# Cross attention and an FP4 feed-forward on eight cores: fp32 score products over 17 partitions in four row groups instead of fp16 stacks built through HBM, plain fp32 feed-forward products instead of split ones, and new orders on every engine

## The chip, the cores and the metric

The kernel runs on the 8 cores of one Trainium2 chip (two dies of four cores). Each core takes 4 of the 32 batch entries and the cores exchange nothing. The metric is the device time of one execution in microseconds on the slowest core; lower is better. Engines: PE (TensorE, with its weight loads shown apart as PEld), DVE (VectorE), ACT (ScalarE), POOL (GpSimd), SP (SyncE, which here issues every DMA).

## The reference

```python
# x (32,100,256), ctx (32,361,256), mask (32,1,100,361) all zero; 16 heads of 16 channels
def attention(q, ctx, mask, wo, bias):
    scores = einsum('bhqd,bhkd->bhqk', heads(q), heads(ctx)) + mask      # keys = values = ctx
    a = einsum('bhqk,bhkd->bhqd', softmax(scores), heads(ctx))
    return relu(merge(a) @ wo.T + bias)
def fp4(v):                                  # blocks of 16 along the last dim
    scale = maximum(max(abs(block)) / 6, 1e-12)
    return GRID[searchsorted(MID, abs(v / scale))] * sign(v) * scale
def ffn(x):                                  # I = 704
    h = silu(fp4(x) @ fp4(w_gate).T) * (fp4(x) @ fp4(w_up).T)
    return fp4(h) @ fp4(w_down).T
x = x + attention(layernorm(x), ctx, mask, wo, bias)
x = x + ffn(layernorm(x))
```

## The kernel before

A core works through 4 batch entries (b = 0 to 3) of 100 rows. Every engine runs one list of steps written out by hand, one call per line; semaphores tie the lists together. What an engine does next is therefore fixed by its list, and a step that waits holds all that stands behind it on that engine.

**Maxima.** For each b and head h, `max_scores(b, h)` on PE multiplies 100 queries by 361 keys into one of three PSUM banks (`MAX_BANKS`), and `read_max(b, h)` on DVE (L759) reduces it to a negated row maximum: 64 such pairs. In b = 0 the product takes the fp16 high parts of queries and keys straight from `q_hi` and `k_hi` (L1204). In b = 1 to 3 it takes them from `query_stack` and `key_stack` (L1199), in which a pair of heads has 96 partitions: three groups of 32 rows that hold high and low fp16 parts. They make one 96-row fp16 product stand for high by high, high by low and low by high.

**How the stacks are made.** ACT rounds keys and queries to fp16 (`high_keys`, `high_queries`), POOL and DVE form the rests (`low_keys`, `low_queries`), SP writes all four to HBM (`spill_keys`, `spill_queries`, L246) and reads them back in the stacked layout (`stack_keys`, `stack_queries`, L249). `stack_max` puts the turned maxima of a batch entry in a 97th row.

**Scores.** `scores(b, n)` for n = 0 to 11 (three tiles of keys times four pairs of head pairs) is two fp16 products over 97 rows, 128 keys by 200 (L1230), into one of two PSUM banks; `exponentials(b, n)` on ACT (L546) takes the exponential of 128x400 into SBUF. `attend(b, kt)` (L1128) is 16 fp32 products of 128 keys by 17 columns (16 channels and a one, which gives the sum of the weights) in four column groups. `sum_rows`, `turn_reciprocals`, `normalize_att`, `project` (L1084, L1095, L772, L1105) end the attention.

**Weights.** Three pieces (gate, up, down) are quantized on DVE, POOL and ACT in passes over 128x1536 elements, written as two fp32r parts, high and low, and turned by PE in 24 groups (`turn_weights`, L1076), each copied out by ACT (`w_copy`, L568).

**Feed-forward.** Unit u = 0 to 7 is half of the 704 columns of one b. `gate_up(u)` and `down(b, part)` use `split_product` (L1136): three fp32r products for each that the mathematics has, 12 of 352 columns in `gate_up`, 9 of 256 in `down`. Between them `take_silu` on ACT, `value_h`, `maxima`, `invert`, `round_of`, `grid_of` on DVE, `take_ratio` and `dequantize` on POOL, `magic` on ACT quantize h; `turn_h` (L1169) turns it and `high_h`, `low_h` (L593, L854) split it.

PE reads a flag that says whether the mask is zero and then runs one of two copies of its list. Here it is zero: the second copy is run, which lies behind the first in the program.

Of the kernel before, what the change touches and what calls it, by code (L numbers as in the profile page):

```python
# [5 lines left out]
F32 = mybir.dt.float32  # L13
F32R = mybir.dt.float32r
# [13 lines left out]
HALVES = D // P  # L28
JS = 4
# [14 lines left out]
PAIRS = H // 2  # L44


SPLIT_ROWS = 3 * PAIR
STACKS = 3
# [4 lines left out]
F16_MAX = 65504.0  # L53
# [5 lines left out]

RAISED = -(1.0 + 2.0 ** -22)  # L60

SCALE_TOP = -(1 << 14)

BANK = 512
MISC, ATT, SCORE, MAXB, TURN = 0, 1, 2, 4, 7
MAX_BANKS = 3


def xattn_ffn(nc, x, keys_t, values, mask, wo_t_in, w_gate, w_up, w_down, key_rows, query_rows, out):
    stack = ExitStack()  # L70
    with stack:
# [6 lines left out]

        ident = sb("ident", [P, P])
        ident_r = sb("ident_r", [P, P], F32R)  # L80
        head_mask = sb("head_mask", [P, 2])
        ones = sb("ones", [STACKS * PAIRS, L], F16)
        neg_half = sb("neg_half", [P, B])
        eps = sb("eps", [P, B])
        least = sb("least", [P, 1])
        minus_least = sb("minus_least", [P, 1])

# [6 lines left out]
        key_t = [sb(f"key_t{b}", [P, HALVES, L]) for b in range(B)]  # L94
        k_hi = [sb(f"k_hi{i}", [P, HALVES, L], F16) for i in range(2)]
        k_lo = [sb(f"k_lo{i}", [P, HALVES, L], F16) for i in range(2)]
        key_stack = sb("key_stack", [SPLIT_ROWS + 1, STACKS, PAIRS, L], F16)
# [5 lines left out]
        q_norm = sb("q_norm", [S, B, D])  # L103
        q_hi = [sb(f"q_hi{i}", [P, HALVES, 2, S], F16) for i in range(2)]
        q_lo = [sb(f"q_lo{i}", [P, HALVES, 2, S], F16) for i in range(2)]
        query_stack = sb("query_stack", [SPLIT_ROWS + 1, STACKS, PAIRS, 2, S], F16)
        neg_max = [sb(f"neg_max{i}", [S, H]) for i in range(2)]
        neg_max_t = [sb(f"neg_max_t{b}", [H, S]) for b in range(B)]
        neg_max_t16 = [sb(f"neg_max_t16{b}", [H, S], F16) for b in range(B)]
        probs = [sb(f"probs{kt}", [P, JS, GS, S]) for kt in range(KT)]  # L110
# [5 lines left out]

# [3 lines left out]
        w_part = [sb(f"w_part_{k}", [P, max(w_n)], F32R) for k in ("hi", "lo")]  # L120
        w_scale, w_inv, w_top = ([sb(f"w_{k}{i}", [P, n // QB]) for i, n in enumerate(w_n)] for k in ("scale", "inv", "top"))
        w_low = w_scale
        mask_abs = w_g[0][0:S, 0:B * L]
        wgu = [sb(f"wgu_{k}", [P, HALVES, 2 * INTER], F32R) for k in ("hi", "lo")]
        wd = [sb(f"wd_{k}", [P, len(DOWN_TILES), D], F32R) for k in ("hi", "lo")]

# [5 lines left out]
        f_shift = sb("f_shift", [S, B])  # L132
        widths = {"x": D, "h": PART}
# [13 lines left out]

        x_t = [[sb(f"x_{k}{i}", [P, HALVES, S], F32R) for k in ("hi", "lo")] for i in range(slots["x"])]
        h_t = [[over[:, i * PT * S:(i + 1) * PT * S].rearrange("p (k q) -> p k q", k=PT) for over in w_part] for i in range(slots["h"])]
        y_out = q_norm  # L150

        psum = stack.enter_context(nc.psum_tensor("psum", [P, 8, BANK], F32))
        flat = psum[:, :, :].rearrange("p b n -> p (b n)")
        q_turn = psum[:, MISC, 0:HALVES * S]
        max_turn = psum[0:H, MISC, 200:200 + S]
        x_turn = psum[:, MISC, 304:304 + HALVES * S]
        flag_turn = psum[0:1, MISC, 304:304 + S]
        down_bank = psum[0:S, MISC, 0:D]
# [7 lines left out]
        gate = [psum[0:S, g, 0:PART] for g, _ in SETS]  # L166
        up = [psum[0:S, u, 0:PART] for _, u in SETS]

# [20 lines left out]
        def by_block(ap, parts=P):  # L189
            return ap.rearrange("p (b k) -> p b k", k=QB)  # L190
# [1285 lines left out]
```

## Time and profile before

| | us |
|---|---|
| time, median of 3 runs | 146.83 (145.37 to 148.54) |
| span of the profiled execution, slowest core (core 2) | 142.0 |
| spans of the 8 cores | 134.7 to 142.0 |
| PE busy | 102.6 (72%) |
| DVE busy | 95.5 (67%) |
| ACT busy | 73.0 (51%) |
| POOL busy | 70.8 (50%) |

The span runs from a core's first to its last recorded instruction. No separate time is given for the profiled execution; its span lies 4.8 us under the median of the timed runs, so 4.8 us is what lies around the span. Busy time of PE is a union of modelled records and overstates how hard it works; starts of neighbouring records give the real pace.

### The profile page before, as it was taken

The numbers are of one execution on the slowest core, as the hardware profiler recorded it, in microseconds if no ns is written. First come the engines' busy times: TensorE is split into PE (matmuls) and PEld (weight loads), VectorE is DVE, ScalarE is ACT, GpSimd is POOL, SyncE is SP. The second block draws the span as 40 slices with busy tenths as digits, with TensorE's granted clock in tenths as the row PEclk, the third lists the DMA queues.
The fourth block names the chain that finished last, engine by engine and source line by source line (L and its number), as shares of the span: only waits on it lengthen the run. The fifth ranks groups of instructions, "written<-read, shape, count | busy, mean of one in ns | idle before, by whom it ended". The sixth has DMA issues, their size and how long they took to land.

```text
span 142.0 us, 2766 instructions; the slowest of 8 cores (134.7 to 142.0 us)
## 1 busy us (share of the span) xinstructions
PE 102.6 (72%) x1021; PEld 77.7 (55%) x1021; DVE 95.5 (67%) x208; ACT 73.0 (51%) x145; POOL 70.8 (50%) x85
## 2 busy tenths in 40 slices
PE   0002367500797279999999799999998997798992
PEld 0001122100354248778777377677997887797781
DVE  2516689950697016573649998818899989999921
ACT  3046349294085034554434889795683456644310
POOL 3032972993049980009408301200977868999500
PEclk9999999999999999999999999999999999999999
DMA  2999687889268992348103000000000000000110
GB/s 67 260 317 332 206 245 175 185 188 197 78 153 126 192 239 85 136 125 162 24 0 123 0 5 0 1 5 0 5 2 5 0 0 5 0 5 7 30 49 29
DMA packets 11999, 13.35 MB, mean 94 GB/s; under 512 B 4104, under 2 KB 10448, under 8 KB 11984
## 3 DMA queue, kind: packets, MB, share of 16 engines
q1 hardware_dynamic: 11984, 13.14, 37.2%
q8 instruction: 10, 0.16, 0.5%
q14 instruction: 5, 0.04, 0.1%
HBM read 10.40 MB, written 2.71 MB: 92 GB/s over the span
## 4 chain that ended last, share of the span: by engine, by line
PE 33%; DMA 24%; DVE 16%; issue 8%; SPq 6%; POOL 5%; ACT 5%; ACTq 0%; POOLq 0%
DMA key_stack<-key_rows 10%; DMA key_t<-in_keys_t 7%; PE psum L1136 6%; PE psum L1230 5%; PE psum L1128 5%; PE psum L1199 5%; DMA query_rows<-q_lo 4%; DMA key_rows<-k_lo 4%; PE psum L1076 3%; DVE w_raw L808 3%; PE psum L1105 3%; DVE w_g L814 3%; SPq L249 2%; PE psum L1084 2%; DVE neg_max L759 2%
## 5 line engine op out<-in xcount | busy, mean ns | idle before, releaser
L759 DVE TENSOR_REDUCE neg_max<-psum 100x1 f32<-100x361 f32 x64 | 30.5, 521 | 19.6 <-PE psum L1199 18.0
L546 ACT ACTIVATE probs<-psum 128x400 f32<-128x400 f32 (+1 forms) x48 | 22.7, 505 | 17.5 <-PE psum L1230 17.1
L1199 PE MATMUL psum<-key_stack,query_stack 96*100 96x361 f16 x48 | 19.6, 457 | 10.5 <-DMA key_stack<-key_rows 9.7
L1230 PE MATMUL psum<-query_stack,key_stack 97*128 97x200 f16 (+1 forms) x96 | 18.1, 301 | 0.9 <-ACT probs L546 0.4
L418 POOL TENSOR_TENSOR w_part_hi<-w_g,w_top 128x1536 fp32r<-128x1536 f32 (+1 forms) x3 | 8.2, 2738 | 18.6 <-DVE w_g L802 18.6
L1199 PEld LDWEIGHTS psum<-key_stack,query_stack 96*100 96x100 f16 x48 | 7.5, 166 | 15.0 <-DMA key_stack<-key_rows 10.4
L1128 PE MATMUL psum<-probs,val_ones 128*17 128x100 f32 (+1 forms) x384 | 12.5, 280 | 3.5 <-issue 3.5
L1230 PEld LDWEIGHTS psum<-query_stack,key_stack 97*128 97x128 f16 (+1 forms) x96 | 10.7, 130 | 6.2 <-issue 2.1
L1128 PEld LDWEIGHTS psum<-probs,val_ones 128*17 128x17 f32 (+1 forms) x384 | 9.3, 108 | 5.4 <-issue 4.4
L1204 PE MATMUL psum<-k_hi,q_hi 32*100 32x361 f16 x16 | 7.1, 527 | 6.3 <-issue 4.5
L1136 PE MATMUL psum<-wgu_hi,x_hi 128*100 128x352 f32 x32 | 10.9, 340 | 0.0
L1136 PE MATMUL psum<-wgu_lo,x_hi 128*100 128x352 f32 x32 | 10.3, 323 | 0.0
L1136 PE MATMUL psum<-wgu_hi,x_lo 128*100 128x352 f32 x32 | 10.3, 323 | 0.0
L385 POOL TENSOR_TENSOR w_raw<-w_raw,w_inv 128x1536 f32<-128x1536 f32 (+1 forms) x3 | 8.2, 2733 | 2.2 <-DVE w_inv L788 2.2
L426 POOL TENSOR_TENSOR x_ratio<-x_val,x_inv 100x256 f32<-100x256 f32 x4 | 2.5, 624 | 12.2 <-DVE x_inv L834 12.2
L1105 PE MATMUL psum<-wo_t,att_raw 128*100 128x256 f32 x32 | 8.2, 402 | 0.0
L418 POOL TENSOR_TENSOR w_part_lo<-w_g,w_scale 128x1536 fp32r<-128x1536 f32 (+1 forms) x3 | 8.2, 2739 | 0.0
L568 ACT CAST wgu_hi<-psum 128x512 fp32r<-128x512 f32 (+1 forms) x8 | 3.6, 455 | 8.9 <-PE psum L1076 8.7
L1048 PE MATMUL psum<-ident,mask_sum 100*1 100x100 f32 x1 | 0.3, 324 | 10.8 <-ACT w_g L597 10.8
L1204 PEld LDWEIGHTS psum<-k_hi,q_hi 32*100 32x100 f16 x16 | 2.3, 162 | 10.3 <-DVE neg_max L759 5.3
L435 POOL TENSOR_TENSOR w_g<-w_g,h_scale 100x352 f32<-100x352 f32 x8 | 6.5, 814 | 2.7 <-DVE w_g L814 2.7
L1076 PE MATMUL psum<-ident_r,w_part_lo 128*128 128x128 f32 (+2 forms) x36 | 6.8, 295 | 1.3 <-ACT wd_lo L568 0.8
(106 smaller groups left out, 263.2 us busy)
## 6 DMA issues: line engine op xcount, KB each, us to landing
key_stack<-key_rows SPq DMA_DIRECT2D x12, 180.5 KB, 5.1
val_ones<-in_values SPq DMA_DIRECT2D x4, 408.0 KB, 5.7
key_t<-in_keys_t SPq DMA_DIRECT2D x4, 361.0 KB, 9.5
query_stack<-query_rows SPq DMA_DIRECT2D x12, 100.0 KB, 4.0
w_raw<-in_w_gate SPq DMA_DIRECT2D x1, 768.0 KB, 9.6
w_raw<-in_w_up SPq DMA_DIRECT2D x1, 768.0 KB, 11.3
key_rows<-k_hi SPq DMA_DIRECT2D x4, 180.5 KB, 5.2
key_rows<-k_lo SPq DMA_DIRECT2D x4, 180.5 KB, 5.8
```

What stands on the lines that cost most here:

```text
L385: nc.gpsimd.tensor_tensor(by_block(w_raw[i][:, :]), by_block(w_raw[i][:, :]), per_block(w_inv[i][:, :], P, w_n[i]), ALU.mult).then_inc(s[" ...
L418: nc.gpsimd.tensor_tensor(by_block(w_part[k][:, 0:w_n[i]]), by_block(w_g[i][:, :]), per_block((w_top, w_low)[k][i][:, :], P, w_n[i]), ALU. ...
L435: nc.gpsimd.tensor_tensor(by_block(deq[k][i][:, :]), by_block(grid[k][i][:, :]), per_block(scale[k][i][:, :], S, widths[k]), ALU.mult).the ...
L546: nc.scalar.activation(probs[kt][0:rows, j, :, :].rearrange("p g q -> p (g q)"), psum[0:rows, SCORE + n % 2, 0:GS * S], ACT.Exp).then_inc( ...
L759: nc.vector.tensor_reduce(neg_max[b % 2][:, h:h + 1], psum[0:S, MAXB + (H * b + h) % MAX_BANKS, 0:L], AX.X, ALU.max, negate=True).then_inc ...
L1076: last = nc.tensor.transpose(turn_bank(rows, BANK).bitcast(F32R)[:, col:col + cols], src, ident_r[0:cols, 0:cols])
L1105: last = nc.tensor.matmul(proj_bank, att[b][:, g, :], wo_t[:, g, :], start=(g == 0), stop=(g == GS - 1))
L1128: last = nc.tensor.matmul(att_bank[PAIR * j:PAIR * j + VW, g * S:(g + 1) * S], val_ones[b][0:rows, kt, h * VW:(h + 1) * VW], probs[kt][0:r ...
L1136: product = nc.tensor.matmul(dst, lhs(l, k), rhs(r, k), start=(first and i == 0), stop=(last and i == len(terms) - 1))
L1199: last = nc.tensor.matmul(dst, query_stack[0:SPLIT_ROWS, b % STACKS, a, c, :], key_stack[0:SPLIT_ROWS, b % STACKS, a, :], start=True, stop ...
L1204: last = nc.tensor.matmul(dst, q_hi[0][rows, half, c, :], k_hi[0][rows, half, :], start=True, stop=not masked)
L1230: last = nc.tensor.matmul(dst, key_stack[0:used, b % STACKS, a, n0:n0 + rows], query_stack[0:used, b % STACKS, a, :, :].rearrange("p c q - ...
```

## The change

- **Maxima.** The product takes 16 partitions of one fp16 rounding of queries and keys (`q16`, `key16`); it only has to come near the maximum. Two PSUM banks instead of three. In b = 0 a product of ones (`fill`, 128 rows, 361 columns) runs before each, and 20 of them run at the start.
- **Scores.** `score(b, n, g)` is one plain fp32 product: 17 partitions of a row group (16 channels and a row of ones against the negated maximum), 128 keys by 100. A unit is four of them instead of two fp16 products of 200. They are interleaved: two of unit n-1 between two of unit n, so that neighbours differ in row group and in bank. Three score banks.
- **No stacks.** Keys arrive already laid out with 32 partitions for each row group, padded: 722 KB for each b instead of 361. All spills and stacks are gone. The queries are turned twice, once for the maxima, once with the maxima beside them (`turn_with_maxima`).
- **Feed-forward.** `gate_up` has 4 plain fp32 products instead of 12 fp32r, `down` 3 instead of 9. Weights are turned once instead of twice (12 groups); `low_x` and `low_h` are gone.
- **Weights on ACT and DVE.** Two of three ACT passes for each piece become one DVE pass (`w_magic`).
- **PE's two copies** change places: the copy for a zero mask comes first.
- Loads, and the lists of all engines, have a new order. The last-placed key piece of b = 0 and the queries of b = 1 to 3 are loads of their own.

The core of the diff:

```diff
-MISC, ATT, SCORE, MAXB, TURN = 0, 1, 2, 4, 7
-MAX_BANKS = 3
+MISC, ATT, SCORE, MAXB, TURN = 0, 1, 2, 5, 7
+SCORE_BANKS = 3
+MAX_BANKS = 2
+PROBS = 6
...
-                    for half in range(HALVES):
-                        a = half * JS + j
-                        dst = psum[0:rows, SCORE + n % 2, half * 2 * S:(half + 1) * 2 * S]
-                        last = nc.tensor.matmul(dst, key_stack[0:used, b % STACKS, a, n0:n0 + rows],
-                                                query_stack[0:used, b % STACKS, a, :, :].rearrange("p c q -> p (c q)"),
+                    used = slice(PAIR * j, PAIR * j + VW)
+                    last = nc.tensor.matmul(dst, key_t[b][used, g, n0:n0 + rows], q_max[b % 2][used, g, :],
+                                            start=(g == 0), stop=not masked, skip_group_check=True)
...
+                    for i in range(GS // 2):
+                        if n:
+                            last = score(b, n - 1, GS // 2 + i)
+                        if n < UNITS:
+                            score(b, n, i)
...
-                    split_product(dst[u % len(SETS)], lambda l, k: x_t[b % slots["x"]][l][:, k, :], lambda r, k: wgu[r][:, k, cols],
-                                  range(HALVES)).then_inc(s[done], 1)
+                    for k in range(HALVES):
+                        last = nc.tensor.matmul(dst[u], x_t[b % slots["x"]][:, k, :], wgu[:, k, cols], start=(k == 0), stop=(k == HALVES - 1))
+                    last.then_inc(s[done], 1)
...
-                nc.scalar.activation(w_g[i][:, :], w_g[i][:, :], ACT.Relu, bias=minus_least[:, :]).then_inc(s["w_above"], 1)
-                nc.scalar.activation(w_g[i][:, :], w_g[i][:, :], ACT.Identity, bias=least[:, :]).then_inc(s["w_magic"], 1)
+                nc.vector.tensor_scalar(w_g[i][:, :], w_g[i][:, :], LEAST, None, ALU.max).then_inc(s["w_magic"], 1)
...
+            def fill(bank, count, cols=L):
+
+                for _ in range(count):
+                    nc.tensor.matmul(psum[:, bank, 0:cols], ones[:, 0:P], ones[:, 0:cols], start=True, stop=True)
```

The loads. On SP's queue, from the start of the program, before:

```order
L238 DMA x_in<-in_x 100x4x256
L235 DMA mask_t<-in_mask 100x4x361
L232 DMA w_raw<-in_w_gate 128x1536
L286 DMA key_stack<-ones 1x24x361
L226 DMA key_t<-in_keys_t 128x722 x2
L232 DMA w_raw<-in_w_up 128x1536
L226 DMA key_t<-in_keys_t 128x722
L246 DMA query_rows_1<-q_lo 128x400
```

and after (`key_t` 128x722 is half of the keys of b = 0, 128x1444 all keys of one b):

```order
L210 DMA x_in<-in_x 100x256
L206 DMA mask_t<-in_mask 100x4x361
L197 DMA key_t<-in_keys_t 128x722
L203 DMA w_raw<-in_w_down 128x1408
L210 DMA x_in<-in_x 100x3x256
L203 DMA w_raw<-in_w_up 128x1536
L200 DMA val_ones<-in_values 128x816
L197 DMA key_t<-in_keys_t 128x1444
L197 DMA key_t<-in_keys_t 128x722
L197 DMA key_t<-in_keys_t 128x1444 x2
L203 DMA w_raw<-in_w_gate 128x1536
```

The second half of the keys of b = 0 now stands behind the down and up weights, three entries' queries, the values of b = 0 and the keys of b = 2; the keys of b = 1 stand two loads further back.

On PE, from the first maxima of b = 1 on, in the copy for a zero mask, before (L1199 maxima, L1062 turned maxima, L1230 scores of b = 0, L1076 weights):

```order
L1199 MATMUL psum<-key_stack,query_stack 100x361 x2
L1062 MATMUL psum<-ident,neg_max 16x100
L1199 MATMUL psum<-key_stack,query_stack 100x361 x4
L1230 MATMUL psum<-query_stack,key_stack 128x200 x4
L1199 MATMUL psum<-key_stack,query_stack 100x361 x2
L1230 MATMUL psum<-query_stack,key_stack 128x200 x4
```

and after (L955 maxima, L826 the queries turned with their maxima, L966 scores):

```order
L955 MATMUL psum<-key_1,q_1 100x361
L826 MATMUL psum<-ident,q_pad 128x100 x4
L955 MATMUL psum<-key_1,q_1 100x361 x5
L966 MATMUL psum<-q_max,key_t 128x100 x2
L955 MATMUL psum<-key_1,q_1 100x361
L966 MATMUL psum<-q_max,key_t 128x100 x4
L955 MATMUL psum<-key_1,q_1 100x361
L966 MATMUL psum<-q_max,key_t 128x100 x4
```

One unit of scores now stands between two maxima, and each has four products instead of two.

On ACT, in the last batch entry's exponentials, before (L587 is the silu of a feed-forward unit, L575 a quantizing pass):

```order
L546 ACTIVATE probs<-psum 128x400 x2
L546 ACTIVATE probs<-psum 105x400
L575 ACTIVATE x_grid<-x_ratio 100x256
L546 ACTIVATE probs<-psum 105x400 x3
L587 ACT_TABLE_LOAD
L587 ACTIVATE w_raw<-psum 100x352
```

and after (L412 exponentials, L447 silu, L428 copies of turned weights):

```order
L412 ACTIVATE probs<-psum 128x400
L447 ACT_TABLE_LOAD
L447 ACTIVATE w_raw<-psum 100x352
L428 COPY wd<-psum 128x512
L412 ACT_TABLE_LOAD
L412 ACTIVATE probs<-psum 128x400 x2
L428 COPY wd<-psum 96x256
L447 ACT_TABLE_LOAD
L447 ACTIVATE w_raw<-psum 100x352
L412 ACT_TABLE_LOAD
L412 ACTIVATE probs<-psum 128x400 x2
```

Two units of the feed-forward are now taken among the exponentials, and the function table is changed five times in the program instead of once.

## Rows read from the trace of the kernel before

**Rows 1.** The page, busy tenths and GB/s in 40 slices of 3.55 us.

```profile
PE   0002367500797279999999799999998997798992
DVE  2516689950697016573649998818899989999921
GB/s 67 260 317 332 206 245 175 185 188 197 78 153 126 192 239 85 136 125 162 24 0 123 0 5 0 1 5 0 5 2 5 0 0 5 0 5 7 30 49 29
```

**Rows 2.** Who waited for whom: us in total, times, longest.

```profile
PE psum L1199 <- DMA key_stack<-key_rows: 9.7, 2, 8.7
```

**Rows 3.** PE's timeline: start us, us, line, operation, shapes, count, idle before.

```profile
16.68 0.80 PE L1204 MATMUL psum<-k_hi,q_hi 32*100 32x361 f16 x2 [4.52 <-issue]
...
36.04 0.84 PE L1199 MATMUL psum<-key_stack,query_stack 96*100 96x361 f16 x2 [8.65 <-DMA key_stack<-key_rows]
...
62.16 1.54 PE L1128 MATMUL psum<-probs,val_ones 105*17 105x100 f32 x32
...
88.99 0.36 PE L1199 MATMUL psum<-key_stack,query_stack 96*100 96x361 f16 x1
```

**Rows 4.** PE's timeline from 93 us, one step after another.

```profile
93.76 0.81 PE L1084 MATMUL psum<-ident,att_raw 128*100 128x4 f32 x8
94.43 0.66 PE L1230 MATMUL psum<-query_stack,key_stack 97*128 97x200 f16 x4
95.02 0.89 PE L1095 MATMUL psum<-ident,att_rec 100*32 100x100 f32 x32
95.85 0.52 PE L1230 MATMUL psum<-query_stack,key_stack 97*128 97x200 f16 x4
96.30 0.88 PE L1128 MATMUL psum<-probs,val_ones 128*17 128x100 f32 x32
97.11 0.52 PE L1230 MATMUL psum<-query_stack,key_stack 97*128 97x200 f16 x4
97.46 1.89 PE L1105 MATMUL psum<-wo_t,att_raw 128*100 128x256 f32 x8
99.19 0.51 PE L1230 MATMUL psum<-query_stack,key_stack 97*105 97x200 f16 x4
```

**Rows 5.** PE's timeline, a `gate_up` and what follows it.

```profile
114.70 0.40 PE L1136 MATMUL psum<-wgu_hi,x_hi 128*100 128x352 f32 x1
...
116.71 0.28 PE L1076 MATMUL psum<-ident_r,w_part_hi 128*96 128x128 f32 x2
```

**Rows 6.** The last pieces of the chain that ended last: start us, us, what.

```profile
136.97 2.37 PE psum L1136 x18
139.37 0.42 DVE q_norm L858
```

**Rows 7.** Core 0, stretches of 4 us: busy of PE, PEld, DVE, ACT, POOL, PEclk, DMA, GB/s.

```profile
68.00:72.00 4.00, 4.00 (x105) 3.15 (x101) 3.61 (x7) 2.04 (x6) 2.83 (x3) 1.00 0.36 109
76.00:80.00 4.00, 4.00 (x24) 3.00 (x26) 2.33 (x6) 2.12 (x6) 0.00 (x0) 0.50 0.02 4
```

**Rows 8.** Core 2's timeline, ACT and DVE.

```profile
12.32 0.79 ACT L511 CAST k_hi<-key_t 128x722 f16<-128x722 f32 x1 [1.14 <-DMA key_t<-in_keys_t]
...
24.96 2.72 DVE L759 TENSOR_REDUCE neg_max<-psum 100x1 f32<-100x361 f32 x6
27.60 1.61 DVE L784 TENSOR_REDUCE w_scale<-w_raw 128x88 f32<-128x1408 f32 x1
...
102.75 1.28 ACT L587 ACT_TABLE_LOAD   x1
104.05 0.46 ACT L587 ACTIVATE w_raw<-psum 100x352 f32<-100x352 f32 x1
```

**Rows 9.** Groups by line and shape: busy us, mean ns, idle before.

```profile
L546 ACT ACTIVATE probs<-psum 128x400 f32<-128x400 f32 x32 | 15.2, 506 | 12.9 <-PE psum L1230 12.6
...
L802 DVE TENSOR_TENSOR w_g<-w_g,w_raw 128x1536 f32<-128x1536 f32 x2 | 3.5, 1742 | 0.0
...
L788 DVE RECIPROCAL w_inv<-w_inv 128x96 f32<-128x96 f32 x2 | 1.5, 746 | 0.0
```

More of the change, by code:

```diff
@@ L1274, in attend_and_feed @@
                     scores(0, n)
                 max_scores(2, 0)
[L1276 to L1277 removed]
+                attend(0, 0)
                 max_scores(2, 1)
[L1279 to L1286 removed]
@@ L1287, in attend_and_feed @@
-                max_scores(2, 5)
-                turn_weights(0, 4)
-                attend(0, 1)
-                max_scores(2, 6)
-                turn_weights(0, 5)
-                for h in range(7, 9):
+                turn_with_maxima(1, after=("queries", 3))
+                max_scores(2, 2)
+                attend(0, 1)
+                for n in range(0, 3):
+                    scores(1, n)
+                max_scores(2, 3)
+                attend(0, 2)
+                max_scores(2, 4)
@@ L1306, in attend_and_feed @@
+                for n in range(11, 13):
                     scores(1, n)
-                max_scores(2, 12)
-                turn_reciprocals(0, after=("weights", 7))
-                scores(1, 6)
+                attend(1, 2)
                 for h in range(13, 15):
                     max_scores(2, h)
-                scores(1, 7)
+                project(0, after=("reciprocals", 0))
+                sum_rows(1)
                 max_scores(2, 15)
-                project(0, after=("reciprocals", 0))
@@ L1336, in attend_and_feed @@
[L1336 to L1348 removed]
+                turn_weights(0, 2, after=("weights", 1))
@@ new lines, in attend_and_feed @@
+                for n in range(3, 5):
+                    scores(2, n)
+                turn_weights(0, 3, after=("weights", 2))
+                max_scores(3, 6)
+                scores(2, 5)
+                max_scores(3, 7)
+                scores(2, 6)
+                max_scores(3, 8)
+                turn_reciprocals(1, after=("weights", 3))
+                max_scores(3, 9)
+                for n in range(7, 9):
+                    scores(2, n)
+                attend(2, 0)
+                for n in range(9, 11):
+                    scores(2, n)
@@ L1349, in attend_and_feed @@
+                for h in range(10, 12):
+                    max_scores(3, h)
+                attend(2, 1)
+                turn_weights(1, 0, after=("reciprocals", 1))
+                max_scores(3, 12)
+                for n in range(11, 13):
                     scores(2, n)
-                for h in range(11, 14):
+                max_scores(3, 13)
+                turn_weights(1, 1, after=("weights", 4))
+                for h in range(14, 16):
                     max_scores(3, h)
-                project(1, after=("reciprocals", 1))
@@ L1366, in attend_and_feed @@
+                turn_with_maxima(3, after=("maxima", 2))
+                sum_rows(2)
+                turn_weights(1, 3, after=("weights", 6))
                 for n in range(0, 2):
                     scores(3, n)
-                sum_rows(2)
-                for n in range(2, 4):
-                    scores(3, n)
-                turn_reciprocals(2, after=("weights", 15))
+                turn_weights(2, 0, after=("weights", 7))
+                scores(3, 2)
+                turn_x(0, after=("maxima", 3))
```

1169 lines of the change are left out of this document (466 added, 703 removed).

## Prediction

> **What bounds the kernel now.** I read the page's 40 slices first, then the waits, then PE's timeline. PE is lightly loaded in the first third and at 9 or more tenths from 57 us on, with DVE beside it at 8 to 9 from 78 us [rows 1]. The first third is a wait for data: the products of b = 0 begin at 16.68, after 4.52 us that no wait explains, those of b = 1 only at 36.04, after 8.65 us on the stacks that come back from HBM [rows 2, 3]. Then PE sets the pace, and for a long while at half speed: one `attend` takes 1.54 us at 62.16 and 0.88 at 96.30 [rows 3, 4]. That is the lower of the two levels, 1.2 against 2.4 GHz. (Core 2's clock field reads 1.00 there, so I go by the records.) Core 0 shows the same in its field: 1.00 at 68 to 72 us, 0.50 at 76 to 80, with PE busy in both [rows 7]. The end is a chain over PE and DVE: the last two `down` and the last result [rows 6].
>
> So I cut the span in four: to the first maximum of b = 1 (36.0), on to the last maximum of b = 3 (88.99), on to the last product (139.4), and 2.6 us of result and store [rows 3, 6]. 4.8 us lie around the 142.0.
>
> **First part: 36.0 becomes 30.2.** The stacks and their waits go. What is late next is the second half of the keys of b = 0. Ahead of it and with it on the queue are 4288 KB, 4.39 MB. The first four slices move 3.46 MB by 14.2 us, the fourth at 332 GB/s [rows 1]; at that rate 4.39 MB have moved at 17.0, and with 1 us for the slowest of the parallel transfers (an estimate) it lands at 18.0, between 16.5 and 20. ACT's list has this copy (0.79, [rows 8]) ahead of the normalizing of the queries of b = 1, and PE's list has `turn_queries(1)` after only two heads of b = 0. So fourteen of sixteen heads wait for it: 18.0 + 0.8 for the copy + 0.6 for the normalizing + 1.1 for four transposes at the low clock (estimates) = 20.5. The 4.52 us ahead of the first product then hardly matter, whether or not the exchanged copies shorten them: two heads start earlier and PE waits again. Each head now has two banks instead of three, and a product of ones ahead of it: reading 0.52, product and filler about 0.8 at the low clock, so 1.3 us for each bank and 0.66 for each head; 14 x 0.66 + 0.4 for `turn_queries(2)` = 9.7. That makes 30.2 (28.5 to 33).
>
> **Second part: 53.0 becomes 48.3.** *DVE's sum.* Six reads take 27.60 - 24.96 = 2.64 us, 0.44 each, with three banks [rows 8]. With two, a bank's round is 0.52 for the read (2.72 less five of 0.44), 0.36 for the product and its way [rows 3], 0.1 for the two hand-offs (an estimate): 0.98, so 0.49 for each head. 48 x 0.49 = 23.5. The three weight maxima 5.1 (1.61 for the smaller one, [rows 8]), three inversions 3 x (0.75 [rows 9] + 0.3 for the compare ahead, an estimate) = 3.1, `w_grid` two at 1.74 and a smaller one, 5.1 [rows 9]. `w_magic` is new and not in the trace: nearest is the whole-piece pass of 1.74 [rows 9], which is its upper bound; it has one operand instead of two, so I take 1.3 (0.87 to 1.74), 3.9 in all. Small steps (two reciprocals, two normalizings, a middle, a shift, the start of x) 4.2, an estimate. Sum 44.9. *PE's sum, at the full clock.* The four fp32 products of 256 columns in `project` take 99.19 - 97.46 = 1.73, 0.43 each, 1.69 ns for a column [rows 4], so a one-pass fp16 product of 361 columns 0.15. 48 x 0.15 = 7.2; eight `attend` at 0.81 = 6.5; two sums at 0.67 and two turned reciprocals at 0.83 = 3.0; one `project` 1.7; six weight groups and four turned queries 4.5 (an estimate). The **scores** are the open price. In `sum_rows` four products of only 4 columns take 0.67 us [rows 4]: there the weight load of 100 fp32 columns sets the pace, 0.168 us each, 0.214 for 128 columns. The 100 moving columns need 0.17. A unit is four such products: 0.86 us if each must load alone, 0.43 if neighbours in different row groups overlap. Before, a unit took 0.15 to 0.23 (two in 0.29 to 0.45, [rows 4]). The nearest rows to an overlap are `attend`'s and the turned reciprocals': 16 fp32 products of 100 columns in four column groups in 0.81 and 0.83 us, 0.05 each against 0.17 alone. They are column groups, not row groups, but they do overlap, so I take 0.43. 36 x 0.43 = 15.5, PE's sum 38.4. DVE's is the longer one. For two engines that wait for each other I take the fill that PE reached in the last part before, 0.93 (next paragraph): 44.9 / 0.93 = 48.3 (44 to 56). ACT, with 36 exponentials at 0.5 [rows 9] and some 20 us of copies and passes (an estimate), stays under both.
>
> **Third part: 50.4 becomes 58.1.** Before, PE's own steps from 88.99 to 139.4 add up, with the prices of [rows 4 to 6]: 8 `gate_up` at 116.71 - 114.70 = 2.01 = 16.1; 8 `down` at 1.07 (18 products in 2.14) = 8.6; 5 `attend` 4.1; 14 score units 2.8; sums, reciprocals and projects 6.5; 12 weight groups and 11 small turns 8.6. That is 46.7 in 50.4 us, 0.93. After: `gate_up` has 4 plain products of 352 columns at 1.69 ns a column, 0.595 each: 2.38 instead of 2.01, so plain fp32 costs more than the three-fold split, which takes 0.16 us a product. 8 x 2.38 = 19.0. `down` 3 x 0.43 = 1.30 instead of 1.07: 10.4. Scores 12 x 0.43 = 5.2; 4 `attend` 3.2; three projects, two sums, two reciprocals 8.2; six weight groups and thirteen turns 7.1. Sum 53.1, / 0.93 = 57.1. DVE's loss of `low_x` and `low_h` shortens the chain of the last units, but it is not the longer sum here and I give it nothing. Four more table loads stand among the exponentials of b = 3. The one before took 1.28, and the silu started 1.30 after it [rows 8], so 5.2 us; ACT then has 17 us of work (6 of it the twelve exponentials, 5 the loads, the rest an estimate) in a stretch in which PE has 16.5, with three score banks between them. I take 1.0 of it as uncovered (0 to 4).
>
> The Trainium skill speaks against this. Its page "ScalarE: Activation LUTs", section "What ACT_TABLE_LOAD costs", puts a switch at 1283 ns for the load and 1380 ns of drain, 2.66 us. By that the four would be 10.6 us, and the third part some 5 us longer. The trace agrees with the load and not with the drain.
>
> **Sum.** 30.2 + 48.3 + 58.1 + 2.6 = 139.2 of span, + 4.8 = 144.0 us, 2% under 146.83. That is just where a measurement of this kernel begins to tell a change from none. This case's own range is 139 to 149.
>
> **Rivals.**
> *The row groups do not overlap* (slower). Every score product then pays its weight load: 0.86 a unit. Place: the second part, where PE's sum becomes 53.9 and the bound, 58.0 instead of 48.3, and the third, 5.2 / 0.93 = 5.6 more: 15.3 more, 159. It decides from about 0.6 us a unit, where PE's sum passes DVE's. For it: no row of before has row groups side by side without a wait. Against: the column groups. Chance 0.15.
> *The clock stays low for long stretches.* Before, cores 0 and 2 both had such stretches [rows 3, 7], and the slowest core counts. Products over 16 and 17 rows fill less of the array than the stacks' 96 did, and a PE that waits for DVE rests more. For 20 us at the low clock in the second part PE does 10 us less of its work, of which DVE's lead hides 4: 6 more, 150. Against: fillers at the start and in b = 0. Chance 0.2.
> *Both lists are well filled* (much faster). Keys at 16.5, `w_magic` at 0.87, fill 0.97: 28.5 + 44 + 54.7 + 1 + 2.6 + 4.8 = 136. For it: no wait for HBM is left to break the lists. Chance 0.2.
> *A table switch costs more than its load*: 149 with the skill's drain, counted as a rule of its own. A silu that starts 1.30 us after the load began speaks against it. Chance 0.03.
> The forecast keeps 0.42.
>
> **Chances.** Faster by over 2% (under 143.9): all of the well filled case, half of the forecast, a little of the low clock, 0.44. Within 2%: 0.4 of the forecast, a third of the low clock, the switch, 0.26. Slower by over 2%: no overlap, half of the low clock, the forecast's tail, 0.30. The range must take in the 136 and most of the no-overlap case's lower side: 135 to 157.
>
> **What the changed profile would show.** The last half of the keys of b = 0 landing at 16.5 to 20 us, and PE waiting for ACT after two heads. First read of b = 1 near 30, last of b = 3 near 78. Score units at 0.43 us where PE runs freely. `gate_up` at 2.38, `down` at 1.30. DVE as the engine that PE waits for in the second part, PE near 93% in the third. Core to core, how long `attend` takes about 1.5 us instead of 0.85. The forecast is wrong if keys land much later, if units take 0.6 us or more, or if DVE waits for PE through the second part.

## The result, and the profile after

The changed kernel takes 177.78 us (median of 4 runs, 177.34 to 178.01) against 146.41 (4 runs): 1.2157 times as long, 95% interval 1.2059 to 1.2255. The forecast of 144.0 and its range up to 157 are both missed. Spans run from 170.5 to 176.1 us; core 3, the slowest, is the one shown. In some runs one die is slower than the other; ratios, here and below, go by runs without that, and where they are too few the median of all runs stands with its range.

The page of after, slices of 4.40 us, answers to [rows 1]:

```profile
PE   6402499979999999989999999999999999999683
DVE  2004226666776256547598826000338747899730
PEclk9985555555555555555555555555899999999999
GB/s 89 274 262 349 331 343 254 15 0 4 2 4 0 2 4 0 4 0 0 0 4 0 4 0 0 0 4 0 0 0 4 4 2 0 23 0 2 4 47 31
```

From 22 us on PE is at 9 tenths in all slices but five, as it was meant to be, and HBM is nearly silent from 35 us until the results are stored. But the granted clock reads 5 tenths, the lower level, in 25 slices in a row. Core 3's clock records have one low stretch, 11.7 to 124.3 us; the seven others rise for 3.4 to 6.8 us at 80 to 83 us and fall again until 117 to 123. Before, the eight cores' clocks rose first at 43 to 72 us and were low for at most 23.9 us after that.

The waits (us in total, times, longest), against [rows 2]:

```profile
DVE q_pad L589 <- PE psum L955: 33.3, 43, 3.2
...
PE psum L826 <- DVE mask_any L668: 6.1, 1, 6.1
```

No engine waits for the stacks any more. DVE's maxima wait 33.3 us for PE; the forecast had PE waiting for DVE, and had named this as a sign that it is wrong.

PE's timeline, against [rows 3 to 6]:

```profile
18.46 0.54 PE L955 MATMUL psum<-key,q 16*100 16x361 f16 x1
...
21.99 0.90 PE L826 MATMUL psum<-ident,q_pad 100*128 100x100 f32 x4 [2.11 <-issue]
...
35.31 0.88 PE L955 MATMUL psum<-key,q 16*100 16x361 f16 x2
...
67.50 2.03 PE L966 MATMUL psum<-q_max,key_t 17*128 17x100 f32 x16
69.46 1.54 PE L898 MATMUL psum<-probs,val_ones 128*17 128x100 f32 x32
...
107.34 0.56 PE L955 MATMUL psum<-key,q 16*100 16x361 f16 x2
107.83 1.54 PE L898 MATMUL psum<-probs,val_ones 105*17 105x100 f32 x32
...
132.11 0.98 PE L966 MATMUL psum<-q_max,key_t 17*128 17x100 f32 x16
133.02 0.89 PE L866 MATMUL psum<-ident,att_rec 100*32 100x100 f32 x32
...
144.53 2.53 PE L918 MATMUL psum<-wgu,x_t 128*100 128x352 f32 x8
146.90 1.46 PE L937 MATMUL psum<-wd,h_t 128*100 128x256 f32 x6
148.20 0.34 PE L883 MATMUL psum<-ident,x_deq 100*128 100x100 f32 x2
```

Read starts, not durations, which overlap. An fp32 product leaves two records, so x16 is two score units. They start 0.91 us ahead of what follows at the full clock (132.11 to 133.02) and 1.96 at the low one (67.50 to 69.46). `gate_up` takes 2.37 and `down` 1.30 us at the full clock.

Is the low clock merely a PE that rests? Core 3, two stretches of 4 us (columns as in [rows 7]):

```profile
44.00:48.00 4.00, 4.00 (x46) 4.00 (x45) 2.91 (x5) 2.20 (x5) 0.00 (x0) 0.50 0.01 2
...
128.00:132.00 4.00, 4.00 (x58) 2.87 (x56) 1.60 (x4) 3.96 (x6) 0.00 (x0) 1.00 0.00 0
```

PE's records fill all 4 us of both, and one is granted 0.50 and the other 1.00. Where the time went (the first maximum of b = 1 and the last of b = 3 are the second products of the rows at 35.31 and 107.34, and start at 35.68 and 107.37):

| part | before | forecast | after |
|---|---|---|---|
| to the first maximum of b = 1 | 36.0 | 30.2 | 35.7 |
| to the last of b = 3 | 53.0 | 48.3 | 71.7 |
| to the last product | 50.4 | 58.1 | 65.9 |
| result and store | 2.6 | 2.6 | 2.9 |
| around the span | 4.8 (taken) | 4.8 | 1.7 |

The 1.7 is 177.84, the time of the very execution profiled, less its span of 176.1. The 4.8 set a span beside the median of other executions.

The end answers to the last rows of [rows 6], in the chain:

```profile
170.62 2.61 PE psum L937 x12
173.24 0.02 issue
173.26 0.42 DVE y_out L661
```

### The profile page after: what moved, and what is told of

It reads as the page before. It is cut to its first block and busy times, and to the rows that moved or that the text cites. A ratio compares the mean times of both kernels' runs of the same rounds, so it can differ in the third digit from the quotient of the medians.

```text
span 176.1 us, 3135 instructions; the slowest of 8 cores (170.5 to 176.1 us)
## 1 busy us (share of the span) xinstructions
PE 154.7 (88%) x1273; PEld 108.7 (62%) x1273; DVE 91.7 (52%) x188; ACT 69.8 (40%) x128; POOL 57.4 (33%) x73
## 5 line engine op out<-in xcount | busy, mean ns | idle before, releaser
L589 DVE TENSOR_REDUCE q_pad<-psum 100x1 f32<-100x361 f32 x64 | 33.1, 529 | 33.4 <-PE psum L955 33.3
L966 PE MATMUL psum<-q_max,key_t 17*128 17x100 f32 (+1 forms) x384 | 45.1, 399 | 0.0
L966 PEld LDWEIGHTS psum<-q_max,key_t 17*128 17x128 f32 (+1 forms) x384 | 39.9, 284 | 2.8 <-issue 2.4
L412 ACT ACTIVATE probs<-psum 128x400 f32<-128x400 f32 (+1 forms) x48 | 23.7, 503 | 31.0 <-PE psum L966 31.0
L955 PE MATMUL psum<-key,q 16*100 16x361 f16 x64 | 29.2, 531 | 0.8 <-DVE q_pad L589 0.8
L918 PE MATMUL psum<-wgu,x_t 128*100 128x352 f32 x64 | 22.3, 501 | 0.0
L955 PEld LDWEIGHTS psum<-key,q 16*100 16x100 f16 x64 | 9.1, 160 | 11.7 <-issue 8.5
L918 PEld LDWEIGHTS psum<-wgu,x_t 128*100 128x100 f32 x64 | 11.3, 182 | 7.8 <-issue 1.8
L826 PE MATMUL psum<-ident,q_pad 100*128 100x100 f32 x32 | 7.3, 383 | 8.6 <-DVE mask_any L668 6.1
L815 PE MATMUL psum<-ones 128*128 128x361 f16 x36 | 12.7, 452 | 2.0 <-POOL eps L247 1.4
L276 POOL TENSOR_TENSOR w_raw<-w_raw,w_g 128x1536 f32<-128x1536 f32 (+1 forms) x3 | 10.6, 3532 | 6.9 <-DVE w_g L627 6.9
L826 PEld LDWEIGHTS psum<-ident,q_pad 100*128 100x128 f32 x32 | 5.1, 218 | 10.6 <-issue 9.9
L937 PE MATMUL psum<-wd,h_t 128*100 128x256 f32 (+1 forms) x48 | 11.4, 381 | 0.0
L849 PE MATMUL psum<-ident,w_raw 128*128 128x128 f32 (+2 forms) x36 | 10.7, 417 | 0.0
## 6 DMA issues: line engine op xcount, KB each, us to landing
key_t<-in_keys_t SPq DMA_DIRECT2D x3, 722.0 KB, 15.9
w_raw<-in_w_down SPq DMA_DIRECT2D x1, 704.0 KB, 10.2
```

The lines of the kernel that those rows point to most:

```text
L276: nc.gpsimd.tensor_tensor(w_raw[i][:, :], w_raw[i][:, :], w_g[i][:, :], ALU.add).then_inc(s["w_rounded"], 1)
L412: nc.scalar.activation(probs[(KT * b + kt) % PROBS][0:rows, j, :, :].rearrange("p g q -> p (g q)"), psum[0:rows, SCORE + n % SCORE_BANKS, ...
L589: nc.vector.tensor_reduce(q_pad[:, b, h, DH:VW], psum[0:S, MAXB + h % MAX_BANKS, 0:L], AX.X, ALU.max, negate=True).then_inc(s["max_read"], 1)
L815: nc.tensor.matmul(psum[:, bank, 0:cols], ones[:, 0:P], ones[:, 0:cols], start=True, stop=True)
L826: last = nc.tensor.transpose(q_turn[:, g * S:(g + 1) * S], q_pad[:, b, g * JS:(g + 1) * JS, :].rearrange("q h d -> q (h d)"), ident[0:S, 0:S])
L849: last = nc.tensor.transpose(turn_bank(rows, BANK)[:, col:col + cols], src, ident[0:cols, 0:cols])
```

## The experiments

Theory A: products on few partitions (16 and 17 in the changed kernel) keep the clock down, however full PE's list is. Against it: only how busy PE is or how often it pauses counts (B), or the mass of fp32 score passes (C). A ratio is against the kernel before, measured beside each version, with medians from 144.1 to 145.8; beside the changed kernel it was 146.4. So a gain over the changed kernel is 1 to 3 us less by the ratios than by the medians, and a loss as much more. Clock times are those of the eight cores' records.

### Rows taken away from the kernel before

```diff
 e1 and e15
-                    used = SPLIT_ROWS + (0 if masked else 1)
+                    used = PAIR
 e1 alone, in max_scores
-                        ... query_stack[0:SPLIT_ROWS, ...], key_stack[0:SPLIT_ROWS, ...]
+                        ... query_stack[0:PAIR, ...], key_stack[0:PAIR, ...]
```

Both leave out most of the split and the scores' maximum; the stacks are built as before.

> Edit on the kernel before: the products for the maxima of b = 1 to 3 and all score products use 32 of the 96 or 97 stacked rows, with the same columns and everything else unchanged (left out of the computation: the low parts and the row of maxima, so the weights are not the reference's). The column times of these products stay as they were. Theory A, few rows keep the clock low: the rise that came at 52 to 73 us on the cores of the kernel before comes later or not at all before the first project, the low clock lasts 10 to 25 us longer, 152 to 160 us. Theory B, the clock goes by how long PE is busy and the rows do not count: 146 us within 2%. Theory C, it is the work of the fp32 scores that costs the time and the clock only follows: also 146 us, as there are none here.

Measured: 164.01 us, ratio 1.121 (1.108 to 1.134). The clock first rises at 75 to 78 or at 102 to 103 us, against 43 to 72 before. PE has as many products of as many columns as before, and loses 18 us. Theories B and C had no change; theory A's 152 to 160 was too low.

> The kernel before with only its scores over 32 rows instead of 97 (they leave out two thirds of the split and the maximum); the maxima keep 96. Beside e1 (both on 32 rows, 12% slower than before) it shows which of the two holds the clock down. If the scores do, the total is 155 to 162; if the maxima do, it is 146 to 150.

Measured: 160.57, ratio 1.115 (1.099 to 1.131), first rise at 74 to 104 us. Fewer rows in the scores alone cost nearly all of it, as the ranges of the two ratios overlap.

### Fillers

```diff
 e3: ahead of every maximum
-                    if b == 0:
+                    if b < B:
                         fill(MAXB + h % MAX_BANKS, 1)
 e7: the same place
+                        nc.tensor.matmul(psum[:, MAXB + h % MAX_BANKS, 0:L], key16[b % 2][:, g, 0:P], key16[b % 2][:, g, :], ...)
 e4: without these and without the 20 at the start
```

> Edit on the changed kernel: the filler product of ones (128 rows, 361 columns) that stands ahead of each maximum of b = 0 stands ahead of all 64. 48 more products. Theory A, full rows raise the clock: second part from 72 to about 50 us and third from 65 to 57, 147 to 155 us in all. Theories B and C: 48 x 0.3 us more on a PE that is the bound, 185 to 192 us.

Measured: 205.02, ratio 1.408 (1.399 to 1.417); low to 98 us or longer on every core. That is above every theory's figure; A is off by the most.

> The changed kernel with a filler ahead of each of the 64 maxima, like e3_fill_all, but the filler multiplies fp16 keys on 128 rows by keys instead of ones by ones. If the clock did not rise in e3 because of what the fillers hold (ones, which never change), it rises here by 60 us and the total is 175 or less. If only the share of one-pass products on few rows beside them matters, the total is as in e3, near 205, with the clock low to about 100 us or later.

Measured: 203.84 (202.10 to 206.77); no rise between 12 and 97 us on any core. The page of e7, slices of 5.03 us:

```profile
PEclk9855555555555555555555555585579999999999
```

What the fillers hold makes no difference, and products on 128 rows between those on few do not help.

> Edit on the changed kernel: no filler products at all, neither the 20 at the start nor the 16 in b = 0. If the fillers do nothing for the clock (it was low all through b = 0 with them), they only lengthen the pace of b = 0, 0.88 us a head against 0.6 without: 14 x 0.28 = 4 us less, 173 to 175 us. If they do hold something up, slower than 178 us.

Measured: 173.70, ratio 1.195 (1.189 to 1.201). The fillers only cost: 4.1 us by the medians, 3.0 by the ratios.

### Rows given to the changed kernel

```diff
 maxima: e2, e16, e17
-                    last = nc.tensor.matmul(dst, q16[b % 2][rows, g, :], key16[b % 2][rows, g, :], ...)
+                    last = nc.tensor.matmul(dst, q16[b % 2][:, g, :], key16[b % 2][:, g, :], ...)
 scores: e5, e13, e16, e17
-                    used = slice(PAIR * j, PAIR * j + VW)
+                    used = slice(0, P)
 exponentials: e16, e17
-                                     psum[0:rows, SCORE + n % SCORE_BANKS, 0:GS * S], ACT.Exp)...
+                                     psum[0:rows, SCORE + n % SCORE_BANKS, 0:GS * S], ACT.Exp, scale=0.0)...
 one bf16 pass: e6, e13, e17
+                    key_t[b][:, :, :].bitcast(bfloat16)[used, g, 2 * n0 + 1:2 * (n0 + rows):2], q_max[b % 2][:, :, :].bitcast(bfloat16)[used, g, 1::2]
```

In e2 the maxima are those of sums over four heads. In e16 and e17 every exponential is 1, so `attend` multiplies a constant.

> Edit on the changed kernel: every product for the maxima takes all 128 partitions of the fp16 queries and keys instead of the 16 of one head (so the value subtracted is not a maximum of that head; times only). Same columns, same number of products; what is lost is that a product on 16 rows may run beside a score product in another row group (0.15 us each at the full clock, 0.3 at the low one, for some 40 of them). Theory A, rows raise the clock: low part ends in b = 1, about 150 us. Theory B, PE rests too often or the clock goes by busy time alone: no rise, 180 to 190 us. Theory C, the work of the scores: as B.

Measured: 183.08 (179.85 to 184.10). The clock rose in b = 0, for 10.2 us from 25 to 28 on, and on five cores again at 54 to 57, but fell each time and was low for some 35 us to 122 to 130. The rise came as expected; that it would hold did not, and theory B's 180 to 190 fits the total. The cores' spans, 168.7 to 182.3 over the four runs, overlap those of the changed kernel (170.5 to 176.2): there is no gain, and a loss is not shown.

> The changed kernel, with each score product over all 128 partitions instead of the 17 of its row group. Its scores are then sums over four heads with their maxima, not the scores. The row groups cannot overlap any more. Theory A (products on few rows keep TensorE's clock low): the clock rises long before 117 us on every core and stays up for more than half of the second part; a unit then takes about 0.86 us at the full clock (four products that must load and stream alone) and the total lies near 178, since the wider products cost about what the clock gives back (165 to 190). Theory B (it is only how busy PE is, not how many rows): the clock stays as in the changed kernel, a unit takes 1.7 us at the low clock and the total rises by some 36 times 0.7, to 200 or more.

Measured: 185.50 (184.84 to 185.82). The clock rises at 63 to 65 us on all cores, for 31 us or more, and is low for only 7 to 10 us after that. The page of e5:

```profile
PEclk9965555555555589999999756999999999999999
```

PE's timeline of e5, a unit (x8) between two maxima at the low clock:

```profile
42.05 2.03 PE L966 MATMUL psum<-q_max,key_t 128*128 128x100 f32 x8
44.01 0.54 PE L955 MATMUL psum<-key,q 16*100 16x361 f16 x1
```

1.96 us, twice the 0.98 of the interleaved row groups. So the wide products raise the clock and lose the overlap. Theory A's 165 to 190 holds, theory B's 200 does not.

> The changed kernel, with each score product as one bf16 pass over the same 17 rows (the upper half of each number is read in place); the scores are rougher. It has a quarter of the score passes. Theory A (few rows): the clock stays low until project(0) and again to the feed-forward; the second part shortens by what the passes cost at the low clock, 36 units of about 0.98 less 0.5, some 17 us, and the total is near 160. Theory C (it is the fp32 score work alone that holds the clock down): the clock rises near 60 us as in the kernel before, and the total is near 145.

Measured: 158.32 (157.97 to 158.90), 19.5 us under the changed kernel. The clock stays low to 53 us or later, shows short rises, and holds from 89 to 105 us on. Theory A's time came out; theory C's 145 did not. But the passes may matter for the clock as well: it holds from 3 us before to 12 us after the last maximum of b = 3 is read, where in the changed kernel it is 13 to 16 us after.

> The changed kernel with each score product as one bf16 pass over all 128 partitions (sums over four heads, not the scores). It closes a square: 17 rows fp32 177.8, 17 rows bf16 158.3, 128 rows fp32 185.5. Theory A (the rows of the score products hold the clock down, whatever their passes): the clock rises by 60 us and stays, and the total is 146 to 152, well under the 158.3 of 17 rows, although the products no longer overlap. Theory B (it is the PE's load): as in e6 with 17 rows, the clock mostly low to 90 us and the total 157 to 161.

Measured: 160.01 (159.67 to 161.30), first rise at 58 to 70 us. Here theory A missed: the clock fell again, to 92 to 96 us, and with the maxima still on 16 rows, wide one-pass scores did nothing for the total. Theory B had said 157 to 161 and a clock mostly low to 90 us, which is what came.

> The changed kernel with maxima and fp32 scores both over all 128 partitions; the exponential takes its input times zero, so that it stays finite (the output is not attention's). e2 widened the maxima alone (183.1), e5 the scores alone (185.5). Theory A (products on 16 and 17 rows hold the clock down): with no such product left, the clock rises in b = 0 and stays up through the second part on all cores; a unit costs 0.88 us, and the total is 165 to 176, under both of the halves. If something else holds it down as well, the clock falls again before 80 us and the total stays at 180 to 188.

Measured: 161.89, ratio 1.128 (1.118 to 1.138). The page of e16, slices of 3.99 us:

```profile
PE   6701339879999999889939999999999999997882
DVE  2004307896768687699996154032484467999531
PEclk9975556999999999999975999999999999999999
```

From 24 to 28 us on the clock is up on all cores; four of them keep it for 129.7 us without a break, the others drop for 3.4 to 6.8 us once at 80 to 88. The total is below theory A's 165 to 176. Each score unit costs nearly twice its overlapped price, and the kernel is still faster than the changed one, by 15.9 us by the medians and 7% by the ratios. Its timeline gives the unit at the full clock and the last maximum:

```profile
35.91 1.03 PE L966 MATMUL psum<-q_max,key_t 128*128 128x100 f32 x8
36.78 0.32 PE L955 MATMUL psum<-key,q 128*100 128x361 f16 x1
...
95.16 0.74 PE L955 MATMUL psum<-key,q 128*100 128x361 f16 x2
```

> As e16, with the scores as one bf16 pass. e13 had these scores with maxima on 16 rows: clock up at 58 to 69 us, 160.0. Theory A: the clock is up from b = 0 on and the total 146 to 153. If one-pass products leave the clock low whatever their rows, it is as in e13, 158 to 161.

Measured: 146.11, ratio 1.018 (1.012 to 1.024); up from 25 to 28 us, with drops of 3.4 to 6.8 us. In one-pass form too, taking the last narrow kind away raised the clock: 160.0 became 146.1.

Is it the constant exponentials? In e2 the clock fell at 35 to 38 us, when the narrow scores began. In e16 it stayed up there on all cores, and the first `attend`, which reads the first exponential, starts at 45 to 48 us. So they do not explain that it held at that point; for what comes after, no run takes them away. Nor does a run separate the narrow products from their alternation with wide ones, which e2, e3, e5, e7 and e13 have between maxima and scores and e16 does not.

The times, in us:

| | scores fp32 | scores bf16 |
|---|---|---|
| maxima 16 rows, scores 17 | 177.8 | 158.3 |
| maxima 16, scores 128 | 185.5 | 160.0 |
| maxima 128, scores 17 | 183.1 | not tried |
| maxima 128, scores 128 | 161.9 | 146.1 |

Neither kind widened alone gains anything where it was tried. Widening the second kind as well brings 161.9, 16 us under the changed kernel, and in the bf16 column 146.1, 12 us under 158.3. That is the main finding: the clock held, but for drops of 3.4 to 6.8 us, once neither kind was narrow.

### The row groups

```diff
 e9, in scores(b, n)
-                    for i in range(GS // 2):
-                        if n:
-                            last = score(b, n - 1, GS // 2 + i)
-                        if n < UNITS:
-                            score(b, n, i)
+                    if n < UNITS:
+                        for g in range(GS):
+                            last = score(b, n, g)
```

> The changed kernel with the four products of a score unit behind one another, all in one row group, instead of interleaved with those of the next unit. If neighbours in different row groups overlap (the theory behind 0.43 us a unit), a unit now takes 0.86 us at the full clock and 1.7 at the low one instead of 0.46 and 0.98; 36 units at the low clock and 12 at the full one give about 30 us more, 205 to 210. If the overlap has nothing to do with the row groups (small products of 17 rows are simply quick), the time stays at 178. The clock should stay low up to 117 us or later in both.

Measured: 193.28, ratio 1.344 (1.333 to 1.355): 15.5 us more than the changed kernel by the medians, 18.5 by the ratios, little over half of what was expected. Its timeline at the low clock in b = 0 (one unit with a maximum, then three units), at the low one in b = 3 (one unit), and at the full one (two units):

```profile
46.52 1.39 PE L966 MATMUL psum<-q_max,key_t 17*128 17x100 f32 x8
47.49 0.54 PE L955 MATMUL psum<-key,q 16*100 16x361 f16 x1
...
50.44 2.85 PE L966 MATMUL psum<-q_max,key_t 17*105 17x100 f32 x24
52.92 0.53 PE L955 MATMUL psum<-key,q 16*100 16x361 f16 x1
...
127.44 2.02 PE L966 MATMUL psum<-q_max,key_t 17*128 17x100 f32 x8
129.40 0.59 PE L883 MATMUL psum<-ident,x_deq 100*128 100x100 f32 x2
...
137.68 1.66 PE L966 MATMUL psum<-q_max,key_t 17*128 17x100 f32 x16
139.27 0.42 PE L849 MATMUL psum<-ident,w_raw 128*96 128x128 f32 x2
```

0.80 us a unit at the full clock against 0.46 interleaved, 1.96 at the low one against 0.98: in these places neighbours in different row groups overlap and those in one group do not. But in b = 0 a unit and a maximum together took only 0.97 at the low clock without interleaving, and three units on end 0.83 each. Why the same products cost half there stays open; it is one reason why the total rose by less than 30 us.

### The start

```diff
 e10: load_x(1), load_keys(0, 1) and load_keys(1) moved up
             load_keys(0, 0)
+            load_x(1)
+            load_keys(0, 1)
+            load_keys(1)
             load_weight(2)
```

> The changed kernel with the second half of the keys of b = 0, the other queries and the keys of b = 1 ahead of the down and up weights on the queue. The mask flag no longer waits on DVE behind the late queries, so the first product comes some 3 us earlier, and the second half of the keys lands near 12 us instead of 20.6. Theory: the first part then ends at 30 to 31 us instead of 35.8, as a head still takes 0.88 us with its filler at the low clock; the rest does not change: total 172 to 174. Rival: weights that arrive later hold DVE's maxima up by as much, and the total stays at 177 to 178.

Measured: 171.65, ratio 1.192 (1.181 to 1.204), 6.1 us less. PE's timeline of e10:

```profile
16.17 0.54 PE L955 MATMUL psum<-key,q 16*100 16x361 f16 x1
...
30.87 0.88 PE L955 MATMUL psum<-key,q 16*100 16x361 f16 x2
```

The first part ends 4.4 us earlier (30.87 against 35.31, the same row). The weights that arrive later delay nothing.

> The changed kernel with the loads of e10 and without any filler (e4). If the two gains add, 6.1 and 4.1 us, the total is 167 to 168; the clock stays low to about 110 us. This would be the changed kernel at its best, still 22 us behind the kernel before.

Measured: 166.43, ratio 1.156 (1.147 to 1.164). With e4's edit on top the gains add up (6.1 + 4.1 expected, 11.4 measured by the medians). But for 3.4 to 6.8 us at 70 to 76 on seven cores, the clock is low to 109 us and later.

### Parts of the change put into the kernel before

```diff
 e11
-            with nc.tensor.If(flagged > 0):
-                attend_and_feed(True)
+            with nc.tensor.If(flagged < 1):
+                attend_and_feed(False)
 e12, in gate_up; down likewise
+                        last = nc.tensor.matmul(dst[u % len(SETS)], x_t[b % slots["x"]][0][:, k, :].bitcast(F32), wgu[0][:, k, cols].bitcast(F32), ...)
 e8, ahead of max_scores(1, 0)
+                for _ in range(6):
+                    nc.tensor.matmul(psum[:, MAXB + H % MAX_BANKS, 0:L], key_t[0][:, 0, 0:P], key_t[0][:, 0, :], start=True, stop=True)
 e14: e8 and e11, and ahead of each maximum of b = 1 a product of key_stack by key_stack over 96 rows
```

> The kernel before with PE's copy for a zero mask placed first, as in the change. Forecast's view: the 4.52 us ahead of the first product that no wait explains may shrink, but the first maxima of b = 1 wait for the stacks from HBM whatever PE did before, so the total stays within 1 us of the kernel before (144 to 147). Rival: reaching the second copy costs PE some microseconds of the way, and the total falls to 141 to 143.

Measured: 144.45 (141.55 to 146.66) beside 144.42 (143.32 to 146.84). The exchanged copies are worth nothing that shows in the total.

> The kernel before with plain fp32 products of the high parts in gate_up and down (4 and 3 instead of 12 and 9); the low parts are still made but not used. By the forecast's prices a gate_up costs 0.37 us more and a down 0.23 more, 8 of each, 4.8 us of PE's time in a part that is 93% full: total 148 to 151. Rival: in the last units PE waits for DVE and ACT anyway, and the total rises by 2 us at most.

Measured: 148.02, ratio 1.030 (1.019 to 1.041): 4.3 us by the ratio, where the prices gave 4.8.

> The kernel before, with six plain fp32 products of keys by keys (128 rows, 361 columns) in PE's wait ahead of the first maximum of b = 1, where it waits 8.65 us for the stacks. They take about 1.2 us each at the low clock, so most of the wait. Theory A: full 128-row fp32 products raise the clock, as project(0) did in the changed kernel; it rises near 36 us instead of 52 to 73, and the part from 36 to 62 us, in which PE's attend took 1.54 instead of 0.88, shortens: total 140 to 144. If the clock falls again with the 96-row products, or if DVE and ACT set the pace there, the total stays within 1 us of the kernel before.

Measured: 144.70 (143.06 to 147.44) beside 144.78. The clock does rise at 30 to 33 us on every core, for 3.4 to 6.8 us, and falls again; the first rise of over 10 us comes at 56 to 69 us. A raised clock is not kept by what raised it once.

> A candidate against the kernel before: its copies exchanged (e11), six fp32 fillers in the wait ahead of b = 1 (e8), and a one-pass filler of keys by keys on 96 rows ahead of each maximum of b = 1. In e11 the three cores whose clock rose for good at 54 to 57 us had spans of 131 to 134, the others 136 to 140.5. If fillers on 96 rows beside maxima on 96 rows raise the clock for good by 50 us on all cores, the total is 138 to 141. If, as in the changed kernel, fillers cost and do not raise it, it is 145 to 149.

Measured: 143.60 (141.09 to 145.72), ratio 1.001 (0.994 to 1.009): no difference. Cores 1 and 2, with the clock up for good or nearly so from 41 to 45 us, had spans of 130; others fell back and had 134 to 140. No version here is shown to beat the kernel before.

## Why the prediction was wrong

**The step that failed** is the term "PE's sum, at the full clock" of the second part: 38.4 us. Core 3's PE ran all of it at the low level, and the part took 71.7 us, 1.87 times the sum. DVE's 44.9, on which the forecast rested, were not the bound. The rival "the clock stays low for long stretches" named the cause, but priced it at 20 us low and 6 lost (10 less a lead of 4, where its own sums, 44.9 and 38.4, differ by 6.5); core 3 was low for 112.6 us. It was put to chance that a stretch might be low, as before; e1, e15 and e16 show that it goes with the rows that both kinds of product use. That was argued for ("fill less of the array") and then not priced for a whole part. With the clock up, the prices held within 9%: e16's second part took 63.2 us (32.39 to 95.54, 6.8 of them low), and the no-overlap rival, whose unit price e16 pays, had given 58.0. Take from e16's 161.9 what its 48 units cost over the overlapped price, 48 x 0.41 = 19.7, and 142 is left, near the forecast. That is an estimate: no run has both the raised clock and the overlap.

The Trainium skill's page "TensorE: Matmul & The Clock Gate", section "Part 1: The HAM clock gate (the "warmup" mystery)", says that the clock's ratio is set "based on how busy the PE has been recently". In the sense of the records that did not suffice here: 4.00 of 4.00 us busy at 0.50.

**First part, 30.2 against 35.7.** The path was right, the sizes not. The keys' second half was there at 20.59 instead of 18.0, as ACT's timeline shows, and a head took 0.88 us instead of 0.66, product and filler 0.88 together at the low clock: 2.6 + 14 x 0.22 = 5.7. The bytes came nearly as forecast, 4.29 MB in the first four slices, to 17.6 us; what was too small there was the 1 us for the slowest transfers, which took nearly 3.

```profile
20.59 0.79 ACT L378 CAST key<-key_t 128x722 f16<-128x722 f32 x1 [2.60 <-DMA key_t<-in_keys_t]
```

One wait was not foreseen: the mask's flag stands on DVE behind the statistics of the late queries (6.1 us for L826 above). It cost little, since PE waited for the keys next.

**Third part, 58.1 against 65.9.** The first 16.9 us, to 124.3, ran at the low clock, which costs about half of them, 8.5, so that without it the part would be 57.4 (an estimate): `gate_up` 2.37 (2.38 forecast) and `down` 1.30 (1.30) were right, and e12 agrees with their sum on the whole kernel. The table loads took their 1.28 each, with the exponential right behind:

```profile
129.48 1.28 ACT L412 ACT_TABLE_LOAD   x1
130.78 0.90 ACT L412 ACTIVATE probs<-psum 128x400 f32<-128x400 f32 x2
```

1.30 again. The Trainium skill's page "ScalarE: Activation LUTs", section "What ACT_TABLE_LOAD costs", adds a drain of 1380 ns, which this trace does not show. PE did not pause for the loads, so their 1.0 was nothing.

**The score unit**, 0.43 against 0.46: right, and for the reason given, as far as the full clock goes; e9 and e16 show 0.80 and 0.87 without the overlap, and b = 0 of e9 stays unexplained. The no-overlap rival falls. (Of the units before, [rows 4] has two in 0.59 as well, beside the 0.29 to 0.45 read.)

**What lies around the span** was 1.7 us and not 4.8: 3.1 too much in the sum, which hid as much of the miss.

**`w_magic`** took 0.95 (bounds 0.87 to 1.74, 1.3 taken), on an engine that was not the bound. **DVE's and PE's fill** could not be tried against 0.93, as PE alone set the pace.

## What to carry to other kernels

Ahead of any sum over TensorE, ask at which clock it will run: a list full of products on 16 or 17 partitions stayed at half speed for over 100 us, while the same list on 128 partitions ran at the full clock but for short drops and was 7% faster, although each score product lost its overlap. Price a rewrite that narrows the contraction at both levels, and take the low one as the forecast if nearly all of PE's time goes to narrow products. Test that by widening all narrow kinds at once: one alone gained nothing (e2, e5, e13).

## What the runs showed of the hardware

- Row groups: four fp32 products of 17 rows, 128 by 100, take 0.46 us interleaved over two row groups and 0.80 in one group, 0.87 on 128 rows, all at the full clock (changed kernel, e9, e16).
- Dense fp32 products on 128 rows raised the clock in what had been a wait, at 30 to 33 us in e8, and it fell within 3.4 to 6.8 us of mixed work.
- Fillers on 128 rows between narrow products did not raise it before 97 us, whether they held ones or data (e3, e7).
- With maxima and scores both on 128 rows the clock rose at 24 to 28 us, in b = 0, and on four cores stayed up for 129.7 us (e16); with either narrow it fell again or rose only from 58 us on (e2, e5, e13).
- In e9 the same four products took 0.97 us with a maximum in b = 0 and 1.96 in b = 3, both at the low clock. Not explained.
